# Expert stages whose weights come laid out in tiles and are split inside the first batch; score masks joined in pairs

**Profiler page.** How to read it: one execution, slowest core, us unless ns; L and a number is a source line. 1 busy time by engine, 2 the same in 40 slices (tenths; PEclk the granted TensorE clock), 3 DMA queues, 4 the chain that set the end, 5 groups by cost and what they waited for, 6 DMA issues and landing times. The chain is left out here.

```text
span 2478.1 us, 42998 instructions
## 1 busy us (share of the span) xinstructions
PE 2273.6 (92%) x14510; PEld 2086.8 (84%) x14510; DVE 1748.8 (71%) x3669; ACT 1265.6 (51%) x2956; POOL 859.3 (35%) x1060
## 2 busy tenths in 40 slices
PE   6999987999999997999979779999999998998697
PEld 5888867989899886888768769989989998998586
DVE  5555446878787786555478768878887887887786
ACT  3332245767676673323244346656656665665452
POOL 2000013323232221000034436656665665664354
PEclk8999978999899997999989889999999999999898
DMA  8000020000000003000010110000000000000101
GB/s 225 1 1 0 6 57 11 0 11 0 11 0 0 1 0 110 1 1 0 7 63 0 27 52 1 0 1 0 0 0 0 0 0 0 1 0 6 46 1 34
DMA packets 39334, 41.69 MB, mean 17 GB/s; under 512 B 11010, under 2 KB 37396, under 8 KB 37908
## 3 DMA queue, kind: packets, MB, share of 16 engines
q1 hardware_dynamic: 39252, 40.60, 5.3%
HBM read 34.83 MB, written 2.10 MB: 15 GB/s over the span
## 5 line engine op out<-in xcount | busy, mean ns | idle before, releaser
L579 ACT ACTIVATE moe_silu<-bank 128x512 f32<-128x512 f32 x112 | 67.1, 599 | 339.5 <-PE bank L60 339.5
L1918 POOL TENSOR_TENSOR mha_raw<-mha_raw,mha_cos 128x256 f32<-128x256 f32 x256 | 197.8, 772 | 101.8 <-DVE mha_part L1939 101.8
L607 DVE TENSOR_TENSOR moe_h<-moe_silu,bank 128x512 f32<-128x512 f32 x112 | 77.0, 687 | 218.7 <-ACT moe_silu L579 218.1
L1920 POOL TENSOR_TENSOR mha_raw<-mha_raw,mha_part 128x256 f32<-128x256 f32 x256 | 205.4, 802 | 20.1
L1862 ACT ACTIVATE mha_raw<-bank 128x384 f32<-128x384 f32 x256 | 120.4, 491 | 161.8 <-PE bank L1778 100.9
L1939 DVE TENSOR_TENSOR mha_part<-mha_raw,mha_sin 128x256 f32<-128x256 f32 x256 | 134.1, 543 | 87.8 <-ACT mha_raw L1862 87.2
L58 PE MATMUL bank<-mha_wqkv_hi,mha_xT_hi 128*128 (+1 forms) x512 | 181.7, 355 | 1.6 <-DVE mha_xT_lo L308 1.6
L1502 POOL TENSOR_TENSOR mla_q_sin<-mla_q,mla_sin 128x128 f32<-128x128 f32 x128 | 56.1, 459 | 364.1 <-ACT mla_q L1430 364.1
L60 PE MATMUL bank<-mha_wqkv_hi,mha_xT_lo 128*128 (+1 forms) x512 | 173.9, 340 | 0.0
L59 PE MATMUL bank<-mha_wqkv_lo,mha_xT_hi 128*128 (+1 forms) x512 | 173.8, 340 | 0.0
L1048 DVE TENSOR_SCALAR mha_core_p<-mha_core_p,mha_core_inv 128x512 f32<-128x512 f32 (+3 forms) x256 | 162.7, 655 | 6.8
(11 more groups left out here) (337 smaller groups left out, 8303.8 us busy)
## 6 DMA issues: line engine op xcount, KB each, us to landing
moe_nat_g<-in_L_ffn_exp_wg SPq DMA_DIRECT2D x2, 1408.0 KB, 11.5
moe_nat_u<-in_L_ffn_exp_wu SPq DMA_DIRECT2D x2, 1408.0 KB, 7.3
moe_nat_d<-in_L_ffn_exp_wd SPq DMA_DIRECT2D x4, 704.0 KB, 8.2
mla_batch<-mla_down SPq DMA_DIRECT2D x4, 640.0 KB, 3.2
x<-in_L_attn_hidden_states SPq DMA_DIRECT2D x1, 2048.0 KB, 8.2
mla_nat_o<-in_L_attn_w_o SPq DMA_DIRECT2D x1, 2048.0 KB, 9.7
ffn_nat_g<-in_L_ffn_w_gate SPq DMA_DIRECT2D x2, 1024.0 KB, 5.6
ffn_nat_u<-in_L_ffn_w_up SPq DMA_DIRECT2D x2, 1024.0 KB, 7.7
```

The lines of the kernel that those rows point to most:

```text
L1918: pool.tensor_tensor(mine, mine, cos[:, t, :].unsqueeze(1).broadcast_to([P, 2, DK]), ALU.mult).then_inc(s_cos, 1)
L1920: pool.tensor_tensor(raw[:, t, 0:QK], raw[:, t, 0:QK], part[:, t, :], ALU.add).then_inc(s_qk, 1)
```

**Timings so far.**

| what | value |
|---|---|
| time, median of 3 | 2486.48 us (2477.17 to 5738.26) |
| time of the profiled execution; its span | 2479.81 us; 2478.1 us |
| mean granted TensorE clock | 0.951 |
| TensorE busy | 2273.6 us, 92% |
| VectorE, ScalarE, GpSimd busy | 71%, 51%, 35% |
| 0 to 42.80 us (ahead of the first expert matmul): TensorE, VectorE, ScalarE busy | 19.94, 25.98, 15.02 us |
| 42.80 to 123.00 us (first batch of moe0): TensorE, VectorE, ScalarE busy | 79.86, 40.42, 25.10 us |
| 402.00 to 937.40 us (mla's heads): TensorE busy | 511.13 us of 535.40 |
| 937.40 to 972.00 us (ahead of moe1's first expert matmul): TensorE busy | 20.65 us of 34.60 |
| ScalarE copy 128x512; VectorE statistics of 16 token tiles; start of the latter in moe0 | 0.60 us; 5.33 us; 9.48 us |
| issue of the load of mla's output weights | 49.55 us |

**Computes.**

```python
def expert_layer(x, gate_w, shared_wg, shared_wu, shared_wd, exp_wg, exp_wu, exp_wd):   # 8 experts x 176, shared 352
    xf = layernorm(x).reshape(T, 256)
    scores = sigmoid(xf @ gate_w.T)
    topk_w, topk_idx = top_k(scores, 2)
    topk_w = topk_w / (topk_w.sum(-1, keepdims=True) + 1e-20) * 2.5
    shared = silu(xf @ shared_wg.T) * (xf @ shared_wu.T) @ shared_wd.T
    h = silu(einsum('td,efd->etf', xf, exp_wg)) * einsum('td,efd->etf', xf, exp_wu)
    all_out = einsum('etf,edf->etd', h, exp_wd)
    return shared + (topk_w[..., None] * all_out[topk_idx, arange(T)[:, None]]).sum(1)

x = x + 0.5 * expert_layer(x)          # moe0; x is 4 x 512 x 256
x = x + latent_attention(layernorm(x)) # mla, 16 heads, causal
x = x + 0.5 * expert_layer(x)          # moe1, the weights of moe0
x = x + 0.5 * sparse_ffn(layernorm(x)) # ffn0
x = x + attention(layernorm(x))        # mha, 16 heads, causal
x = x + 0.5 * sparse_ffn(layernorm(x)) # ffn1
```

**Modification.** The host concatenates the expert stage's weights into 14 tiles, already turned, each with its gate, up and down columns, the shared expert's three tiles first; the kernel loads them in four chunks and turns nothing. The block that turned the weights is gone. Splitting is spread over the first batch: the first three tiles ahead of it, tile n + 3 in step n; the low part of the down weights falls to GpSimd, and the low parts overwrite the natural tiles in place. The tokens come in four loads, one per batch. The layer norm's statistics are taken batch by batch, and ScalarE instead of VectorE normalizes. Fewer weights of mla (without the output part) and more of moe1 (two of four chunks) are loaded ahead, during the stage before. In the attention stages score tiles 2 and 0 of a head, neighbours in a bank, get their masks in one matmul of double width.

```diff
-        ln = LayerNorm(nc, outer, name + "_ln", c)
-            turn = Turn(nc, ctx, name + "_w", c.bank[0:6], groups)
...
-                @block.vector
-                def _(dve):
-                    ln.dve_stats(dve, lambda t: c.x[:, t, :])
-                    turn.dve(dve)
-                    dve.wait_ge(shaped, 7)
-                    dve.tensor_copy(expert_of_r[:], expert_of[:])
+        ln = Norm(nc, outer, name + "_ln", c)
...
                     def hidden(n):
+                        if first:
+                            pe.wait_ge(s_up_lo, n + 1)
...
                     def project(n):
+                        if first:
+                            pe.wait_ge(s_out_lo, n + 1)
...
+                def split_up(n):
+                    if n in (first for first, _ in CHUNKS):
+                        weights.wait(act, str(chunk_of(n)))
+                    act.activation(w_hi[:, n, gate_up], natural(n, gate_up), ACT.Copy).then_inc(s_up_hi, 1)
+
+                def split_out(n):
+                    act.activation(w_hi[:, n, out_of], natural(n, out_of), ACT.Copy).then_inc(s_out_hi, 1)
...
                         if n >= 1:
                             split_hi(n - 1)
+                        if first and n + ST < MT:
+                            split_up(n + ST)
+                            split_out(n + ST)
+                        if n == ST + 3 and not last_batch:
+                            normal(b + 1, lambda t: at(c.x, (b + 1) * TB + t))
...
+                for n in range(ST):
+                    split_up(n)
+                normal(0, lambda t: c.x[:, t, :])
                 x.act(act, 0)
+                for n in range(ST):
+                    split_out(n)
...
+                def split_out(tiles):
+                    for n in tiles:
+                        pool.wait_ge(s_out_hi, n + 1)
+                        hi, lo = tile(n, out_of)
+                        pool.tensor_tensor(lo, natural(n, out_of), hi.bitcast(F32), ALU.subtract).then_inc(s_out_lo, 1)
...
+                def split_up(n):
+                    dve.wait_ge(s_up_hi, n + 1)
+                    hi, lo = tile(n, gate_up)
+                    dve.tensor_tensor(lo, natural(n, gate_up), hi.bitcast(F32), ALU.subtract).then_inc(s_up_lo, 1)
...
-                        if n == XT_FIRST + 1 and not last_batch:
-                            normal(b + 1, lambda t: at(c.x, (b + 1) * TB + t))
+                        if first and n + ST < MT:
+                            split_up(n + ST)
+                        if first and n == 1:
+                            dve.wait_ge(s_shaped, 5)
+                            dve.tensor_copy(expert_of_r[:], expert_of[:]).then_inc(s_expert_of, 1)
+                        if first and 2 <= n < B + 1:
+                            stats(n - 1)
...
-        for i in self.PARTS[part]:
-            out = self.score(i)
-            mm3(pe, out, [x[:, i * P:(i + 1) * P] for x in self.qT], [x[:, 0:(i + 1) * P] for x in self.kT], True, False)
-            last = pe.matmul(out[:, i * P:(i + 1) * P], self.c.ident_r[:], self.c.causal_r[:], start=False, stop=True,
-                             skip_group_check=True)
-        last.then_inc(self.scored, 1)
+        tiles = self.PARTS[part]
+        for i in tiles:
+
+            mm3(pe, self.score(i), [x[:, i * P:(i + 1) * P] for x in self.qT], [x[:, 0:(i + 1) * P] for x in self.kT],
+                i == tiles[0], False)
+
+        diagonal, n_tiles = tiles[0] * P, len(tiles)
+        out = self.score_bank[0 if part != 1 else 1][:, diagonal:diagonal + n_tiles * P]
+        pe.matmul(out, self.c.ident_r[:], self.c.causal_r[:, 0:n_tiles, :].rearrange("p n k -> p (n k)"), start=False, stop=True,
+                  skip_group_check=True).then_inc(self.scored, 1)
...
-        todo = [(moe, "moe0", l0, moe_weights(l0), "g"), (mla, "mla", a, mla_weights(l0_attn), "xqo"),
-                (moe, "moe1", l0, moe_weights(l0), "g"), (ffn, "ffn0", l1, ffn_weights(l1), "gud"),
+        todo = [(moe, "moe0", l0, moe_weights(l0), "0"), (mla, "mla", a, mla_weights(l0_attn), "xq"),
+                (moe, "moe1", l0, moe_weights(l0), "01"), (ffn, "ffn0", l1, ffn_weights(l1), "gud"),
```

More of the change, by code:

```diff
@@ L31 @@
 XT = FX // P
-MT = -(-(FX + FS) // P)
-LAST = FX + FS - (MT - 1) * P
+ST = -(-(FS + NE) // P)
+MT = ST + XT
+ROUTER = FS - (ST - 1) * P
+TW = 2 * D + D
+CHUNKS = ((0, 3), (3, 7), (7, 11), (11, 14))
 ROUTE_SCALE = 2.5
@@ L78, in __init__ @@
         place(self)
+        self.come = {part: nc.alloc_semaphore(f"{name}_came_{part}") for part in self.loads}
     def sb(self, part, n, shape):
@@ L99, in load_ahead, with load, load_part, wait @@
         for part in self.ahead:
-            for dst, src in self.loads[part]:
-                sp.dma_start(dst, src).then_inc(self.come, 16)
-    def load(self, sp, part, sem):
+            self.load_part(sp, part)
+    def load(self, sp, part):
         if part not in self.ahead:
[L105 to L113, removed]
+            self.load_part(sp, part)
+    def load_part(self, sp, part):
+        for dst, src in self.loads[part]:
+            sp.dma_start(dst, src).then_inc(self.come[part], 16)
+    def wait(self, eng, part):
+        eng.wait_ge(self.come[part], 16 * len(self.loads[part]))
 class Turn:
@@ L316, in setup @@
     with ExitStack() as ctx:
-        loaded = nc.alloc_semaphore("x_loaded")
         made = nc.alloc_semaphore("constants_made")
         shaped = nc.alloc_semaphore("constants_shaped")
+        causal = ctx.enter_context(nc.sbuf_tensor("causal", [P, 2, P], F32))
+        c.x_loaded = [nc.alloc_semaphore(f"x_loaded{b}") for b in range(B)]
         with nc.Block() as block:
@@ L322, in _, with rows @@
             def _(sp):
-                sp.dma_start(c.x[:], x_in.rearrange("b (t p) d -> p (b t) d", p=P)).then_inc(loaded, 16)
+                def rows(b):
+                    sp.dma_start(c.x[:, b * TB:(b + 1) * TB, :],
+                                 x_in[b].rearrange("(t p) d -> p t d", p=P)).then_inc(c.x_loaded[b], 16)
+                rows(0)
                 weights.load_ahead(sp)
-                sp.wait_ge(loaded, 16)
+                for b in range(1, B):
+                    rows(b)
             @block.gpsimd
@@ L343, in _ @@
                 dve.tensor_copy(c.ident_r[:], c.ident[:])
-                dve.tensor_copy(c.causal_r[:], c.causal[:])
+                dve.tensor_copy(c.causal_r[:], causal[:])
                 dve.tensor_copy(c.ones2_r[:], c.ones2[:])
 def moe_weights(w):
-    full = (MT - 1 - XT) * P
     def place(self):
[L352 to L364, removed]
+        self.at, self.nat = {}, []
@@ L365, in moe_weights, with moe @@
+        for i, (first, end) in enumerate(CHUNKS):
+            self.nat.append(self.sb(str(i), i, [P, end - first, TW]))
+            self.at[f"lo{i}"] = self.end
+            self.loads[str(i)] = [(self.nat[i][:], w["tiles"][:, first * TW:end * TW].rearrange("p (n c) -> p n c", c=TW))]
     return place
-def moe(nc, c, name, w, weights, following):
+def moe(nc, c, name, w, weights, following, starts=False):
     with ExitStack() as outer:
         sb = lambda n, s, d=F32: outer.enter_context(nc.sbuf_tensor(f"{name}_{n}", s, d))
-        up = {m: [sb(f"{m}_hi", [P, KD, MT * P], F32R), sb(f"{m}_lo", [P, KD, MT * P], F32R)] for m in "gu"}
-        down = [sb("d_hi", [P, MT, D], F32R), sb("d_lo", [P, MT, D], F32R)]
-        earlier, expert_of_r = sb("earlier", [P, TB, NE, NE]), sb("expert_of_r", [P, FX], F32R)
-        ln = LayerNorm(nc, outer, name + "_ln", c)
[L378 to L394, removed]
-            turn = Turn(nc, ctx, name + "_w", c.bank[0:6], groups)
[L396 to L448, removed]
-                @block.vector
-                def _(dve):
-                    ln.dve_stats(dve, lambda t: c.x[:, t, :])
-                    turn.dve(dve)
-                    dve.wait_ge(shaped, 7)
-                    dve.tensor_copy(expert_of_r[:], expert_of[:])
-        following.hold(outer, "ahead", following.size_ahead)
@@ new lines, in moe, with tile, natural @@
+        weights.hold(outer, "all", max(weights.size, following.size_ahead))
+        w_hi = sb("w_hi", [P, MT, TW], F32R)
+        w_lo = [weights.rounded(f"lo{i}", [P, end - first, TW]) for i, (first, end) in enumerate(CHUNKS)]
+        chunk_of = lambda n: next(i for i, (first, end) in enumerate(CHUNKS) if n < end)
+        def tile(n, cols):
+            i = chunk_of(n)
+            return [w_hi[:, n, cols], w_lo[i][:, n - CHUNKS[i][0], cols]]
+        def natural(n, cols):
+            i = chunk_of(n)
+            return weights.nat[i][:, n - CHUNKS[i][0], cols]
@@ L459, in moe @@
+        gate_up, out_of = slice(0, 2 * D), slice(2 * D, TW)
+        up_at = lambda m, k, cols=slice(0, P): slice("gu".index(m) * D + k * P + cols.start, "gu".index(m) * D + k * P + cols.stop)
+        earlier, expert_of_r = sb("earlier", [P, TB, NE, NE]), sb("expert_of_r", [P, FX], F32R)
+        expert_of = sb("expert_of", [P, FX])
```

(126 more changed lines are left out.)

24 lines of the change are left out of this document (11 added, 13 removed).

**After the run.** Faster: a run takes 1.5% less time than it did.

The changed kernel takes 2443.5 us (median of four, 2439.19 to 2445.94), the kernel before 2482.65 us; the ratio is 0.985, 95% interval 0.9835 to 0.9864, some 37 us less. One execution of the kernel before took 5738.26 us: its median of four counts it, the ratio leaves it out. The profiled execution after the change is the fastest of the four, 2439.19 us, so the traces differ by 40.6 us, more than the 37 measured. TensorE is still busy 92% of the span, which went from 2478.1 to 2437.5 us; its mean granted clock went from 0.951 to 0.956.

The account below looks back on a forecast made before the run. TensorE, busy 92% of the span, was taken to set the time. Savings of 21 + 19 - 5 + 6 = 41 us from 2480 to 2486 gave about 2441 us, 8 times in 10 between 2424 and 2460.

Parts of the forecast that it names:

- The earlier start: First expert matmul of both expert stages: less to wait for ahead of it, 21 us saved in the first, 19 in the second.
- The chain: Expert stages, from the turning of the normalized tokens to the first expert matmul: 8.5 us, predicted to stay.
- The charge for splitting inside the first batch: First batch of each expert stage: splitting moved into its steps was charged 2.5 us per stage, 5 us.
- The named mechanism: First batch of each expert stage: some steps carry a split and statistics beside the product; charged 2.5 us per stage.
- The masks: Attention heads: one double-width mask matmul of about 0.12 us replaces 0.06 and 0.11; 0.05 us less in 128 heads, 6 us.
- The strongest rival: TensorE's granted clock falls from 0.951 as idle stretches vanish; at 0.93 about 2492 us; no chance of its own given.
- the output weights of the attention: Attention's start: these weights now load there; the shift into the stage should stay hidden behind turning the query weights.

**Why the prediction was right in its sum and wrong in two of its terms.**

The main cause is the earlier start of the two expert stages. Their first expert matmul comes 22.5 us earlier in moe0 (20.30 us instead of 42.76) and 18.3 us earlier in moe1 (16.5 us after mla's end instead of 34.8). With the score masks put back one to a tile and all else of the change kept, the kernel took 0.9888 of the time before (0.9871 to 0.9904): 27.8 of the roughly 37 us are the rest of the change, and its trace shows them in the expert stages, 15.8 and 13.3 us shorter than before.

- **The earlier start: right.** The prediction put it at 21 us in moe0 and 19 in moe1, by keeping the 8.5 us from the turned tokens to the first expert matmul and replacing everything ahead of that by one batch's norm and three tiles' splits. The chain stayed at 8.6 us, as said. Waiting for three tiles only is about half of it: with all 14 tiles split ahead of the first batch the first expert matmul came at 35.05 us in moe0, and the kernel took 2460.52 us, 17 us more than the changed one.
- **The charge for splitting inside the first batch: wrong, and the step that failed.** The prediction charged 2.5 us per stage, 5 us in all, because VectorE and ScalarE were busy only 40 and 25 of 80 us there. Behind the first expert matmul the stages lost 7.1 and 5.5 us, 12.6 in all. The named mechanism gave less than charged: three steps per stage carry a split and a batch's statistics, VectorE is busy 13.60 of 15.10 us in them, and they take 5.03 instead of 4.42 us, 1.8 us per stage. The larger part was not foreseen: ten steady steps in every batch of both stages, 80 in all, take 0.07 us more, 5.6 us. TensorE doesn't wait in them; its matmuls lie further apart. Giving the down weights tensors of their own left the step at 4.42 us, and what lengthened it stays open. The remaining 3 us or so are mostly changes from one batch to the next: three of six took 12.9 us instead of 11.4, each with the granted clock at 0.50, 1.2 GHz, for a part of it (155.7 to 159.1 us, for one), where before one of six did.
- **The masks: the size nearly right, by luck, and the way wrong.** The prediction took the joined mask at 0.12 us and the two narrow ones at 0.17, so 0.05 us a head. In the trace before, 0.12 us is what a 256-wide matmul takes behind another (523.27 to 523.39); the joined one follows a narrow one and takes 0.17 us itself. The gain comes from two neighbours instead, the first of the small score matmuls and the first value matmul, which stand behind a wider matmul now and take 0.06 instead of 0.11 us each; part of these 0.10 us is given back later in the head. A steady mla head fell from 7.73 to 7.67 us, a steady mha head from 12.25 to 12.19 on average. Measured with nothing else changed, the joined masks are worth 4.0 us (0.7 to 7.2); with separate masks put back the changed kernel took 2452.3 us instead of 2443.5, 8.8 us more, the two measured at different times.
- **mla's 15.6 us in the trace: half of it clock.** The masks explain 4 us of it. About 8 us are a granted clock of 0.99 in the two middle batches where the profiled execution before had 0.95, 136.6 against 131.4 us a batch, a difference of which the masks make 1 us. Some 3 us came ahead of the first head (95.5 us instead of 98.3). No run shows that the change fixes this clock: with joined masks these batches ran at 0.99 in three kernels and at 0.97 in three others, with separate masks at 0.95, 0.96 and 0.99. And with the masks joined and nothing else changed, the mean clocks of ten executions (0.945 to 0.951) were no higher than before (0.948 to 0.952). The interval of the measured ratio, not this one trace, says what the change is worth.
- **The strongest rival did not come.** It was that TensorE's granted clock falls from 0.951 as its idle stretches vanish; the clock is 0.956, and 0.953 to 0.956 in the four executions. Nor did the output weights of the attention, now loaded in its own prologue, delay anything: issued at 291.3 us, they landed in 10.4, and TensorE took them up at 314.7.

The sum came out near because the term that failed is small beside the two that held: 21 + 19 - 5 + 6 was 41 us, and 40.8 - 12.6 in the trace of the expert stages, plus 4 to 9 for the masks, is 32 to 37, where 37 were measured. The predicted 2441 us stand beside 2443.5.

**What to carry to other kernels.**

Where a stage starts by preparing all its weights, ask how much of them the first step needs: three of fourteen tiles sufficed here, and that alone was worth 17 us over preparing all fourteen without any turning. The turning itself did not vanish: the host does it now, and the device time does not count it. When work is moved into a running loop, look for room in the steps that will carry it, not in the mean of the stage: VectorE was half idle in the batch and 90% busy in the three steps that mattered. And a stage that gains several times what its rows explain should first be compared by granted clock.

**What the hardware showed that was not expected.**

A few nanoseconds per matmul, without any wait, add up. The steady step before (136 to 149 us) and after (121 to 131 us), by ScalarE's silu:

```profile
135.84 0.60 ACT L579 ACTIVATE moe_silu<-bank 128x512 f32<-128x512 f32 x1 [3.24 <-PE bank L60]
...
140.19 0.60 ACT L579 ACTIVATE moe_silu<-bank 128x512 f32<-128x512 f32 x1 [3.24 <-PE bank L60]
...
144.55 0.60 ACT L579 ACTIVATE moe_silu<-bank 128x512 f32<-128x512 f32 x1 [3.24 <-PE bank L60]
```

```profile
121.60 0.60 ACT L527 ACTIVATE moe_silu<-bank 128x512 f32<-128x512 f32 x1 [1.34 <-PE bank L63]
...
126.02 0.60 ACT L527 ACTIVATE moe_silu<-bank 128x512 f32<-128x512 f32 x1 [3.31 <-PE bank L63]
...
130.44 0.60 ACT L527 ACTIVATE moe_silu<-bank 128x512 f32<-128x512 f32 x1 [3.31 <-PE bank L63]
```

The same 25 matmuls take 4.35 and 4.42 us at a full granted clock. From the trace's start times, the 256-wide ones lie 114.3 ns apart before and 118.1 after, the 512-wide ones 229.0 and 231.3. With twelve of each in a step that is the whole 0.07 us. Placing the turned tokens and hidden values ahead of the weights in SBUF gave steps of 4.45 and 4.41 us in turn: the pattern changed, the loss did not.

VectorE's comparison of 128x256 scores took 1.46 us instead of 0.42 while GpSimd ran an affine select of the expert map, in the timeline of moe0 after the change:

```profile
21.28 1.43 POOL L582 TENSOR_SCALAR_AFFINE_SELECT moe_expert_of<-moe_expert_of 8x1408 f32<-8x1408 f32 x1
...
21.52 1.46 DVE L635 TENSOR_TENSOR moe_beats<-moe_scores 128x256 f32<-128x256 f32 x1
...
22.91 0.41 DVE L636 TENSOR_TENSOR moe_ties<-moe_ties,moe_earlier 128x256 f32<-128x256 f32 x1
```

It cost nothing that shows here: the first three steps of this batch take 2.94, 2.76 and 4.63 us, 10.3 together, where those of the other batches take 10.1 to 10.5. It may have cost something where all 14 tiles were split ahead of the first batch: beside seven GpSimd subtractions in a row a VectorE subtraction took 1.25 us instead of 0.69, and a step behind them took 5.03 us instead of 4.42. The Trainium skill, page "GPSIMD Engine Reference", section "Key points", says that GpSimd shares its SBUF interfaces with VectorE and contends with VectorE instructions that have two SBUF inputs. The trace agrees: the comparison has two such inputs and took 1.46 us, against 0.41 for another two-input instruction of that size (L636) when GpSimd was done.
